# ScalarE's order in a recurrence stage: the exponential ahead of the projection copies, the norm later

## The edit

In stage A ScalarE takes the exponential of the next pair right behind its key, ahead of the w1T turns and the projection copies; the norm of x2 runs one step later, behind the projection copies. VectorE takes the maximum of z behind the statistics of x2 and the denominator scan, and GpSimd waits for an older norm before it writes the shared columns again. In the drain of stage C the last two pairs use other banks for the down projection, TensorE no longer waits there for outputs to be taken, and VectorE takes the butterflies of one sequence and the outputs of one pair later.

```diff
--- before.py
+++ after.py
@@ -311,8 +311,12 @@
 
             return bank(s if g == LAST else 2 * PAIR + s, n, at)
 
-        def down_bank(s, n=BANK, at=0):
-            return bank(3 * PAIR + s, n, at)
+        def down_of(g):
+
+            return {LAST - 1: PAIR, LAST: 2 * PAIR}.get(g, 3 * PAIR)
+
+        def down_bank(g, s, n=BANK, at=0):
+            return bank(down_of(g) + s, n, at)
 
         def act_seqs(g):
 
@@ -431,6 +435,8 @@
             def a_x2_rstd(h, p):
                 cols = slice(h * PAIR, (h + 1) * PAIR)
                 mv, rstd = x2_mv[:, cols, :], x2_rstd[:, cols]
+                if p >= 2:
+                    pool.wait_ge(z_ready, (p - 1) * PAIR)
                 rsqrt(x2_mean, mv, x2_veps[:, cols], x2_var, rstd, x2_rs, p)
                 if p == PAIRS - 1:
                     return
@@ -598,7 +604,7 @@
                     nc.scalar.activation(w1T[:, :, o * P:(o + 1) * P], bank16(4 * h + 2, DIM, j * DIM).rearrange("p (c o) -> p c o", c=KC), ACT.Identity,
                                          bias=unround_bias[:, :], scale=LOW_SCALE).then_inc(w1_ready, 1)
 
-            stage_a(act, (0, a_key), (1, w1_turn), (1, a_project), (0, a_exp), (1, a_log), (1, a_recip), (0, w1_round), (2, a_norm))
+            stage_a(act, (0, a_key), (0, a_exp), (1, w1_turn), (1, a_project), (3, a_norm), (1, a_log), (1, a_recip), (0, w1_round))
 
 
             act.wait_ge(tern_in, 32)
@@ -695,12 +701,12 @@
                 for s, n in act_seqs(g):
                     if s == 0:
                         act.wait_ge(f2_ready, g + 1)
-                    nc.scalar.activation(rq[s], down_bank(s), ACT.Identity, bias=round_bias[:, :], scale=f2[:, ds(n, 1)]).then_inc(rq_ready, 1)
+                    nc.scalar.activation(rq[s], down_bank(g, s), ACT.Identity, bias=round_bias[:, :], scale=f2[:, ds(n, 1)]).then_inc(rq_ready, 1)
 
             def c_turn_rq(g):
                 for s, n in act_seqs(g):
                     act.wait_ge(rqT_ready, n + 1)
-                    nc.scalar.activation(rqT[s], bank16(3 * PAIR + s, HID2), ACT.Identity, bias=unround_bias[:, :], scale=LOW_SCALE).then_inc(rqT_copied, 1)
+                    nc.scalar.activation(rqT[s], bank16(down_of(g) + s, HID2), ACT.Identity, bias=unround_bias[:, :], scale=LOW_SCALE).then_inc(rqT_copied, 1)
 
             act.sem_inc(qT_ready, PAIR)
             nc.scalar.preload_act_table_set("natural_log_exp_and_others")
@@ -847,8 +853,8 @@
 
             diagonal()
             x_group(1)
-            stage_a(dve, (1, a_num), (at_step(1), lambda: x_group(2)), (3, a_max), (at_step(PAIRS), lambda: w2_absmax(0)), (0, a_entries),
-                    (2, a_x2_stats), (0, a_den), (at_step(2), lambda: x_group(3)), (at_step(3), lambda: x_group(4)), (at_step(1), w1_scales), (at_step(PAIRS), lambda: w2_absmax(1)),
+            stage_a(dve, (1, a_num), (at_step(1), lambda: x_group(2)), (at_step(PAIRS), lambda: w2_absmax(0)), (0, a_entries),
+                    (2, a_x2_stats), (0, a_den), (3, a_max), (at_step(2), lambda: x_group(3)), (at_step(3), lambda: x_group(4)), (at_step(1), w1_scales), (at_step(PAIRS), lambda: w2_absmax(1)),
                     (1, a_parts), (1, a_mix))
 
 
@@ -1014,22 +1020,27 @@
                 for s, n in pair_seqs(g):
                     dve.wait_ge(relu_ready, n + 1)
                     nc.vector.tensor_tensor(sq[s], up_bank(g, s), sq[s], ALU.mult).then_inc(sq_ready, 1)
-                    if g in DVE_FLIES:
-                        dve.wait_ge(fly2_ready, n - 1)
-                        dve.wait_ge(sq_ready, n + 1 + PAIR)
-                        a, b = (t[s].rearrange("p (h l t) -> p h l t", h=2, l=2) for t in (sq, fly1))
-                        nc.vector.tensor_tensor(b[:, :, 0, :], a[:, :, 0, :], a[:, :, 1, :], ALU.add)
-                        nc.vector.tensor_tensor(b[:, :, 1, :], a[:, :, 0, :], a[:, :, 1, :], ALU.subtract).then_inc(fly1_ready, 1)
-                        dve.wait_ge(had2_ready, n - 1)
-                        dve.wait_ge(fly1_ready, n + 1 + PAIR)
-                        b, c = (t[s].rearrange("p (h t) -> p h t", h=2) for t in (fly1, fly2))
-                        nc.vector.tensor_tensor(c[:, 0, :], b[:, 0, :], b[:, 1, :], ALU.add)
-                        nc.vector.tensor_tensor(c[:, 1, :], b[:, 0, :], b[:, 1, :], ALU.subtract).then_inc(fly2_ready, 1)
+                    if g in DVE_FLIES and n != LAST * PAIR - 1:
+                        butterflies(g, s)
+
+            def butterflies(g, s):
+
+                n = g * PAIR + s
+                dve.wait_ge(fly2_ready, n - 1)
+                dve.wait_ge(sq_ready, n + 1 + PAIR)
+                a, b = (t[s].rearrange("p (h l t) -> p h l t", h=2, l=2) for t in (sq, fly1))
+                nc.vector.tensor_tensor(b[:, :, 0, :], a[:, :, 0, :], a[:, :, 1, :], ALU.add)
+                nc.vector.tensor_tensor(b[:, :, 1, :], a[:, :, 0, :], a[:, :, 1, :], ALU.subtract).then_inc(fly1_ready, 1)
+                dve.wait_ge(had2_ready, n - 1)
+                dve.wait_ge(fly1_ready, n + 1 + PAIR)
+                b, c = (t[s].rearrange("p (h t) -> p h t", h=2) for t in (fly1, fly2))
+                nc.vector.tensor_tensor(c[:, 0, :], b[:, 0, :], b[:, 1, :], ALU.add)
+                nc.vector.tensor_tensor(c[:, 1, :], b[:, 0, :], b[:, 1, :], ALU.subtract).then_inc(fly2_ready, 1)
 
             def c_max_rq(g):
                 for s, n in pair_seqs(g):
                     dve.wait_ge(had2_ready, n + 1)
-                    nc.vector.tensor_reduce(a2[:, ds(n, 1)], down_bank(s), AX.X, ALU.max, apply_absolute_value=True).then_inc(a2_ready, 1)
+                    nc.vector.tensor_reduce(a2[:, ds(n, 1)], down_bank(g, s), AX.X, ALU.max, apply_absolute_value=True).then_inc(a2_ready, 1)
 
             def c_unit_rq(g):
                 dve.wait_ge(a2_ready, (g + 1) * PAIR)
@@ -1043,7 +1054,7 @@
                     s, n = pair_seqs(g)[1]
                     dve.wait_ge(f2_ready, g + 1)
                     dve.wait_ge(rqT_ready, n - 1)
-                    nc.vector.tensor_scalar(rq[s], down_bank(s), f2[:, n:n + 1], ROUND, ALU.mult, ALU.add).then_inc(rq_last, 1)
+                    nc.vector.tensor_scalar(rq[s], down_bank(g, s), f2[:, n:n + 1], ROUND, ALU.mult, ALU.add).then_inc(rq_last, 1)
 
             def c_worth_rq(g):
                 dve.wait_ge(q2_ready, g + 1)
@@ -1052,20 +1063,24 @@
                     s, n = pair_seqs(g)[1]
                     dve.wait_ge(down2_ready, n - 1)
                     dve.wait_ge(rqT_ready, n + 1)
-                    nc.vector.tensor_scalar(rqT[s], bank16(3 * PAIR + s, HID2), LOW_SCALE, LOW_SHIFT, ALU.mult, ALU.add).then_inc(rqT_last, 1)
+                    nc.vector.tensor_scalar(rqT[s], bank16(down_of(g) + s, HID2), LOW_SCALE, LOW_SHIFT, ALU.mult, ALU.add).then_inc(rqT_last, 1)
 
             def c_out(g):
+                if g != LAST - 2:
+                    out_pair(g)
+
+            def out_pair(g):
                 for s, n in pair_seqs(g):
                     if s == 0:
                         dve.wait_ge(d2_ready, g + 1)
                     dve.wait_ge(down2_ready, n + 1)
-                    nc.vector.scalar_tensor_tensor(seq(x_all, n), down_bank(s, DIM), d2[:, ds(n, 1)], seq(x_all, n), ALU.mult, ALU.add).then_inc(y_ready, 1)
+                    nc.vector.scalar_tensor_tensor(seq(x_all, n), down_bank(g, s, DIM), d2[:, ds(n, 1)], seq(x_all, n), ALU.mult, ALU.add).then_inc(y_ready, 1)
 
             dve.sem_inc(x4_ready, PAIR)
             dve.sem_inc(sq_ready, PAIR)
             stage_c(dve, (4, c_max_rq), (1, c_x3_norm), (4, c_unit_rq), (0, c_hidden), (at_step(0), s2_spread_scale), (2, c_x4), (4, c_factor_rq), (4, c_worth_rq), (3, c_square),
                     (1, c_max), (0, c_ffn), (at_step(0), down_weights), (1, c_row_inv), (3, c_limit_rq), (1, c_softmax), (4, c_out), (0, c_x3_stats), (2, c_max_xq),
-                    (0, c_x3_means), (2, c_unit_xq), (2, c_factor_xq))
+                    (0, c_x3_means), (at_step(PAIRS + 1), lambda: butterflies(LAST - 1, 1)), (2, c_unit_xq), (2, c_factor_xq), (at_step(PAIRS + 1), lambda: out_pair(LAST - 2)))
 
         @block.tensor
         def _(pe):
@@ -1308,9 +1323,10 @@
             def c_hadamard2(g):
                 for s, n in pair_seqs(g):
                     pe.wait_ge(fly2_ready, n + 1)
-                    pe.wait_ge(y_ready, n + 1)
+                    if g < LAST - 1:
+                        pe.wait_ge(y_ready, n + 1)
                     for j in range(OC2):
-                        last = mm(down_bank(s, P, j * P), fly2[s][:, j * P:(j + 1) * P], had, start=True, stop=True)
+                        last = mm(down_bank(g, s, P, j * P), fly2[s][:, j * P:(j + 1) * P], had, start=True, stop=True)
                     last.then_inc(had2_ready, 1)
 
             def c_turn_rq(g):
@@ -1320,7 +1336,7 @@
                     else:
                         pe.wait_ge(rq_ready, n + 1)
                     for j in range(OC2):
```

(13 more changed lines are left out.)

## The computation

```python
x = x + wkv(w, u, layernorm(x), ctx)            # L0 recurrence: k = layernorm(x), v = ctx, per channel over 128 tokens
x = x + int8_ffn(layernorm(x), w1, b1, w2, b2)  # one quantization scale for the whole tensor, gelu between
x = x + attention(layernorm(x), ctx)            # QW, KW, VW on the channels, softmax over 256
x = x + hadamard_bitlinear_ffn(x)               # fwht, per token int8, ternary w_up, relu squared, fwht, ternary w_down

def wkv(w, u, k, v):      # one step of the scan over tokens, without its running maximum
    y = (p + exp(u + k) * v) / (q + exp(u + k))
    p, q = exp(w) * p + exp(k) * v, exp(w) * q + exp(k)
```

## The kernel as it stood

| what | value |
|---|---|
| median of three runs | 257.32 us |
| the profiled execution's own time / its span | 258.66 / 256.7 us |
| mean granted TensorE clock | 0.953 |
| busy, share of the span: PE, DVE, ACT, POOL | 83%, 78%, 70%, 53% |
| starts of the multiply to parts (L818) in stage A, us | 19.76, 28.89, 37.51, 44.35, 53.99, 61.41, 71.37, 78.49 |
| from 22 to 80 us: ACT norm (L585) waits for x2_shift of POOL | 4.3 us, 4 times |
| from 22 to 80 us: DVE entries (L801) waits for ACT's exponential | 5.8 us, 5 times |
| from 22 to 80 us: ACT logarithm (L573) waits for the way back | 13.5 us, 7 times |

### One profiled run, no edit

One profiled execution on the slowest core, in us unless ns is written; L12 is line 12 of the kernel. 1 busy time (PEld: TensorE's weight loads), 2 busy tenths in 40 slices (PEclk: granted clock), 3 DMA queues, 4 the chain that ended last, 5 costly groups with the idle time before them and its releaser, 6 DMA issues.

```text
span 256.7 us, 4443 instructions
## 1 busy us (share of the span) xinstructions
PE 213.5 (83%) x1465; PEld 164.8 (64%) x1472; DVE 200.4 (78%) x462; ACT 180.2 (70%) x359; POOL 135.7 (53%) x249
## 2 busy tenths in 40 slices
PE   8596978798795779888678799999999999796773
PEld 8485877577672334334456578897979788685542
DVE  3698999678588778989467866979696977779872
ACT  1662766686666779999166978899998686956701
POOL 3222567344432179952133789696969697921100
PEclk9997799889797999999799999999999999999979
DMA  5949410110000000001001100011111102010011
GB/s 165 305 149 314 157 41 22 41 41 4 0 0 0 1 3 0 0 3 41 0 0 41 43 1 20 24 42 43 41 43 40 43 3 83 0 43 18 23 43 42
DMA packets 11898, 12.35 MB, mean 48 GB/s; under 512 B 1122, under 2 KB 11364, under 8 KB 11876
## 3 DMA queue, kind: packets, MB, share of 16 engines
q1 hardware_dynamic: 11152, 11.54, 13.8%
q10 hardware_dynamic: 724, 0.53, 0.8%
HBM read 7.87 MB, written 2.10 MB: 39 GB/s over the span
## 4 chain that ended last, share of the span: by engine, by line
DVE 27%; POOL 17%; PE 14%; ACT 5%; issue 3%; DVEq 0%
DVE h_max L904 6%; POOL x_all L479 3%; POOL z_all L520 3%; POOL z_all L530 3%; POOL z_all L521 3%; POOL z_all L529 3%; DVE entries L932 3%; PE psum L1313 2%; PE psum L1247 2%; DVE a L1032 2%; DVE z_all L1016 2%; DVE kn_all L743 2%; PE psum L1240 1%; PE psum L1234 1%; POOL kn_all L491 1%
## 5 line engine op out<-in xcount | busy, mean ns | idle before, releaser
L1110 PE MATMUL psum<-diag_bonus,entries 128*128 128x128 f32 x128 | 28.0, 323 | 5.1 <-ACT v_all L568 3.5
L1110 PEld LDWEIGHTS psum<-diag_bonus,entries 128*128 128x128 f32 x128 | 23.8, 232 | 7.2 <-ACT v_all L568 6.0
L1135 PE MATMUL psum<-w1T 128*128 128x512 bf16 x69 | 19.6, 428 | 3.0 <-DVE parts L825 2.7
L623 ACT ACTIVATE hid<-psum,vecs,s1x 128x1024 f32<-128x1024 f32 (+1 forms) x17 | 18.9, 1153 | 2.0 <-PE psum L1186 1.8
L904 DVE TENSOR_REDUCE h_max<-hid 128x1 f32<-128x1024 f32 (+1 forms) x17 | 18.4, 1153 | 2.3 <-ACT hid L623 2.3
L1111 PE MATMUL psum<-cst,states 128*128 128x128 f32 x64 | 20.1, 314 | 0.0
L479 POOL TENSOR_TENSOR x_all<-parts,x_all 128x256 f32<-128x256 f32 x16 | 11.8, 758 | 15.2 <-DVE parts L938 14.9
L657 ACT ACTIVATE psum<-psum,neg_max 128x256 f32<-128x256 f32 x32 | 14.3, 445 | 7.1 <-DVE neg_max L955 6.9
L398 POOL TENSOR_TENSOR x_veps<-x_mv,ln_eps 128x2 f32<-128x2 f32 x16 | 8.2, 512 | 20.5 <-DVE x_mv L738 19.9
L1313 PE MATMUL psum<-cst,z_all 128*128 128x128 f32 x128 | 16.2, 280 | 3.0 <-DVE x_all L1062 3.0
L1247 PE MATMUL psum<-kT_all,log_den 128*128 128x256 f32 x64 | 16.8, 408 | 1.1 <-DVE x_all L974 0.9
(11 more groups left out here) (194 smaller groups left out, 648.7 us busy)
## 6 DMA issues: line engine op xcount, KB each, us to landing
ctx_all<-in_ctx SPq DMA_DIRECT2D x16, 128.0 KB, 2.1
hid<-in_L_ffn_w SPq DMA_DIRECT2D x2, 1024.0 KB, 8.3
ctx_all<-v_all SPq DMA_DIRECT2D x16, 128.0 KB, 2.0
out<-x_all SPq DMA_DIRECT2D x16, 128.0 KB, 1.7
x_all<-in_x SPq DMA_DIRECT2D x3, 512.0 KB, 3.7
x_all<-in_x SPq DMA_DIRECT2D x2, 256.0 KB, 4.6
raw_tern<-in_up_t SPq DMA_DIRECT2D x1, 512.0 KB, 7.1
raw_tern<-in_down_t SPq DMA_DIRECT2D x1, 512.0 KB, 8.0
```

The source lines that it names most:

```text
L623: nc.scalar.activation(hid[:, dst:dst + n], psum[:, src:src + n], ACT.Gelu, bias=b1_col[:, c:c + 1], scale=s1x[:, c:c + 1]).then_inc(gelu_ ...
L1110: mm(out, entry[:, 1:SPAN], diag_bonus[:, c, :], start=True, stop=False)
L1135: mm(bank(b, rhs.shape[-1]), lhsT, rhs, start=True, stop=True)
```

## Timing with the edit

The edit cost 3.8% of the run time.

The changed kernel took 266.51 us (median of four, 266.12 to 267.91) against 257.62 us of the kernel before in the same comparison: a ratio of 1.038, 95% interval 1.034 to 1.043. The profiled execution of the changed kernel has a span of 264.6 us against 256.7, 7.9 us more.

A forecast was written before the change was run, and what follows sets the result against it. Bound taken: hand-offs of the recurrence stage (stage A), with no engine full. Terms 1.5 + 1.2 + 0.3 + 3.3 - 1.3 = 5.0 us more than before; forecast 262.0 us, range 257.3 to 267.0.

The forecast's parts named there:

- The loop: Stage A: each step becomes one TensorE and ScalarE chain of 8.5 to 8.9 us; six steps some 51 us, +1.5.
- 0.3 for VectorE: Stage A: VectorE's maximum, taken later, loses about 0.3 us.
- The low clock: Stage A: longer TensorE gaps put two ways back at the low clock, 4.40 us against 2.76 each, +3.3 us.
- The second pair: Stage A's second pair, whose projection copies were long done before, loses about 1.2 us.
- What comes back: About 0.6 us regained at the end of stage A and 0.7 in stage C's drain, -1.3 together.
- The way to a faster kernel: Stage A: removed x2_shift waits, 4.3 us, are on the loop and TensorE's clock stays high: about 254.7 us; faster 0.17.

## Review

### Why the direction was right and the size too small

The main cause: with ScalarE's exponential of the next pair ahead of the copies of the last projections, the way back of the denominators and numerators, which needs these copies out of its banks, begins only after the next pair's keys and exponential. TensorE stands idle for 2.1 to 2.5 us in five of six steps, and in four of them its clock is at 1.2 GHz for most of the way back or all of it. With the exponential alone put back behind the copies the changed kernel took 255.81 us instead of 266.51; with the exponential alone moved the kernel before took 266.97 us instead of 258.21; with idle multiplications in the gap of the changed kernel it took 258.80 us.

- **The loop.** Predicted: a step is one chain through TensorE and ScalarE of 8.9 us, or 8.5 with one chunk of w1T, at the high clock, with a gap of about 2.5 us; six steps make some 51 us. Right: with eight idle multiplications in each gap the changed kernel ran at the high clock, and its four middle steps took 7.95 and 8.26 us with one chunk and 8.74 twice with two, all six 50.50; the gaps without them were 2.12 and 2.48 us. Against the old order with idle multiplications of its own (47.88 us) the changed one costs 2.62 us over the six steps; predicted were 1.5, and 0.3 for VectorE.
- **The low clock: the step that failed.** Predicted: two ways back at the low clock, +3.3 us. The sum set out from steps that were all at the high clock, so it had to add every slow way back of the changed kernel, and not two. In these six steps there were four, of 5.28, 4.40, 4.40 and 4.37 us against 2.76, which is 7.41 us over the high clock. Kept at work, TensorE gave back 6.87 us of them (57.37 against 50.50). The old order had two, 3.24 us over the high clock, and idle multiplications gave back only 1.72 us there (49.60 against 47.88): the step behind the first slow one was short, 7.42 us, while in the changed order slow steps of 9.90, 10.38 and 10.35 us follow one another. So of the 7.77 us that the steps grew by, some 5.15 is the clock and 2.62 the loop. This split is an estimate from one trace of each kernel, the old order's idle multiplications did not keep the clock up everywhere (0.96), and a second trace of the old order, with only the drain changed, took 48.39 us. I gave the clock's loss to a few steps although the trace of before showed that gaps of about 1 us were sometimes enough for it (0.97 us ahead of a way back of 4.40, 0.96 us ahead of one of 2.76).
- **The second pair.** Predicted: +1.2 us, since its copies, long done in the old order, now come late. Measured: +2.06 us. They did come late: the first pair's way back began at 17.72 instead of 14.31 us (15.77 in the second trace of the old order). But that alone costs nothing: with TensorE kept at work it began at 17.51 us, and the second multiply to parts at 29.35 us, against 29.38 in the old order with idle multiplications. Nor does the low clock alone: with the exponential put back the first way back took 4.37 us from 15.60 on, and the second multiply to parts began at 28.94 us. In the changed kernel both came together, a way back of 4.37 us from 17.72 on, and VectorE, which had slack there, waited 1.32 us for it.
- **What comes back.** Predicted: 0.6 us at the end of stage A and 0.7 in the drain. Measured: 0.40 and, between the two traces, 1.40. The drain's part is less sure: the new drain took 25.28, 25.31, 25.32, 26.04 and 26.07 us in five traces, the old one 26.68, 26.68 and 25.88 us in three; with the new drain alone the ratio was 0.998 (0.993 to 1.004), no difference that can be told.
- **The way to a faster kernel.** Predicted as the strongest rival: the removed wait for x2's shift, 4.3 us, was on the path, which would give 254.7 us. The kernel with the late norm and without the early exponential took its six steps in 46.91 us, against 49.60 and 48.39 in two traces of the old order, so the rest of the change may well be worth something there; but with the early exponential another chain is the longest, and VectorE waits 10.3 us for the way back.

Added up, the traces lengthened by 7.9 us where the sum had 5.0: 2.67 more in the six steps, 0.86 more for the second pair, and some 0.6 more that came back. (The sum on top of the 257.32 us of before is 262.3 us, a little above the 262.0 that was forecast.) The medians lie a further 1.0 us apart, 8.9 us, because the profiled execution of the kernel before was itself a long one (258.66 us, where the median is 257.62). The direction was right for the reason given, the chain through the copies, and the size too small mainly by the clock.

The Trainium skill, TensorE: Matmul & The Clock Gate, section "What's actually happening", says that the low level is the default and that activity releases it; the trace agrees, with the same 24 matmul instructions of a way back in 4.40 us after a gap of 2.12 us and in 2.76 us after 1.95 us of filler and 0.33 us of idle time (once in 2.76 us after the longer gap too). Its section "HAM oscillation — how this bites in real kernels" describes a wait between short groups of matrix products after which each group starts slow again; there the wait is for a DMA, here it is for ScalarE's copies, and four of six steps show it.

### What to carry to other kernels

Before an instruction is moved ahead on an in-order engine, ask what it waits for and who waits for what now stands behind it: here an exponential that VectorE wanted early held up two copies that freed TensorE's banks. Price a gap that this puts into TensorE's work twice, as itself and as the low clock behind it; if it comes back in every step, count the low clock in most of them (here four of six), and when the sum starts from steps at the high clock, count every slow one. And try the parts of a bundle alone: this one held a small gain (255.81 us, a ratio of 0.993) under a loss.

### What I had not expected

- The clock was the larger part: with nothing moved but idle multiplications added, the changed kernel fell from 266.51 to 258.80 us, and the kernel before from 258.99 to 256.58 us (medians; the ratio is 0.988), though TensorE was already busy for 81% and 83% of the span.
- A filler must fit: 16 float32 multiplications of 128x128 were 32 in the trace and took 3.74 us in a gap of 2.1 to 2.5, and the kernel stayed at 265.31 us with every step at the high clock; 8 took 1.95 us and gave 258.80.
- A gap lets the low clock in only sometimes: after 2.12 us of idle time the way back took 2.76 us once (from 47.01 us) and 4.40 and 5.28 us in the two steps beside it. In the runs beside the experiments that enter the ratios the kernel before spread from 255.40 to 259.02 us, with mean granted clocks of 0.972 and 0.954 at these ends.
